# The gates' stationary one-hot tile, contiguous per token and made by eight comparisons

### Which function is being tuned?

```python
q = (x @ Wq).reshape(b, t, H, 2, DK)                 # H=4, K=8, NK=128, E=4096
s1, i1 = jax.lax.top_k(sim1, K)                      # sims of q1, q2 with two key tables
s2, i2 = jax.lax.top_k(sim2, K)
final_scores, pk_idx = jax.lax.top_k(all_scores, K)  # all_scores = s1 + s2
final_indices = take_along_axis(i1 * NK + i2, pk_idx)
hidden = silu(einsum('btd,bthkd->bthk', x, e_down[final_indices]))
hidden = hidden * relu(final_scores)
out = einsum('bthk,bthkd->btd', hidden, e_up[final_indices])
```

### What was edited?

`hot2` goes from groups of four interleaved tokens (the 128 weights of one matmul lie 4 elements apart) to 128 adjacent elements per token. One `tensor_tensor` comparison of 1,024 elements becomes eight `tensor_scalar` comparisons of 128, each with one float32 number per partition; those numbers are kept in a new float32 tile, `second`, so the merge's step 10 copies its rows with two instructions instead of one.

```diff
-        hot2 = sb("hot2", [P, 2, GH, P, GI], BF16)
+        hot2 = sb("hot2", [P, 2, GB, P], BF16)
...
+        second = sb("second", [P, ND, NG])
...
-        iota2 = sb("iota2", [P, P, GI], BF16)
+        iota2 = sb("iota2", [P, P], BF16)
...
-            pool.iota(iota2[:], pattern=[[1, P], [0, GI]], base=0, channel_multiplier=0,
+            pool.iota(iota2[:], pattern=[[1, P]], base=0, channel_multiplier=0,
...
-                    dve.tensor_copy(pick[:, t - 1, 0:2, :], lay_t[:, 0:2, :]).then_inc(merge_c, 1)
+                    dve.tensor_copy(pick[:, t - 1, 0:1, :], lay_t[:, 0:1, :])
+                    dve.tensor_copy(second[:, t - 1, :], lay_t[:, 1, :]).then_inc(merge_c, 1)
...
-                dve.tensor_tensor(hot2[:, n % 2, :, :, :], iota2[:].unsqueeze(1).to_broadcast([P, GH, P, GI]),
-                                  picks[:, 1, :].rearrange("p (h g) -> p h g", g=GI).unsqueeze(2).to_broadcast([P, GH, P, GI]), ALU.is_equal)
+                for g in range(GB):
+                    dve.tensor_scalar(hot2[:, n % 2, g, :], iota2[:], second[:, d, b * GB + g:b * GB + g + 1], None, ALU.is_equal)
...
-                        ins = pe.matmul(out[:, g, :], hot2[:, n % 2, g // GI, :, g % GI], hot1[:, n % 2, :, g // GI, k, :, g % GI],
+                        ins = pe.matmul(out[:, g, :], hot2[:, n % 2, g, :], hot1[:, n % 2, :, g // GI, k, :, g % GI],
```

### What did one profiled run look like?

The page is one execution under the profiler, slowest core; times in us unless marked ns, Lnnn a source line. Parts: engine busy times, 40 slices in busy tenths (PEclk is TensorE's granted clock), DMA queues, the critical chain, the costliest instruction groups (busy, mean ns, idle before and its releaser), DMA issues.

```text
span 490.4 us, 8848 instructions; the slowest of 8 cores (484.0 to 490.4 us)
## 1 busy us (share of the span) xinstructions
PE 422.4 (86%) x2365; PEld 373.4 (76%) x2365; DVE 427.6 (87%) x984; ACT 189.6 (39%) x475; POOL 296.2 (60%) x276
## 2 busy tenths in 40 slices
PE   5889579969999888887899995979999997879887
PEld 5889569969989566665677894879898995657665
DVE  2699999995769999999886899898897698999996
ACT  2324313323335354545532233233334263445551
POOL 4857993753756578887414334127647466888762
PEclk9798869989989999899999998789999899999889
DMA  7204221422113444456300313013211232443442
GB/s 200 93 3 128 86 87 43 138 73 86 45 53 105 113 125 130 128 137 182 97 2 1 128 45 129 2 44 132 83 60 50 83 96 64 121 138 109 135 129 86
DMA packets 21362, 45.26 MB, mean 92 GB/s; under 512 B 9334, under 2 KB 9974, under 8 KB 21312
## 3 DMA queue, kind: packets, MB, share of 16 engines
q1 hardware_dynamic: 11808, 37.27, 24.2%
q0 software_dynamic: 9504, 7.41, 6.1%
HBM read 70.82 MB, written 1.05 MB: 147 GB/s over the span
## 4 chain that ended last, share of the span: by engine, by line
PE 37%; DVE 30%; issue 23%; DMA 6%; ACT 3%; DVEq 1%; SPq 0%; ACTq 0%; POOL 0%; POOLq 0%
PE B L953 19%; PE O L1001 11%; DVE acc L803 5%; DVE rows L791 4%; DMA rows<-experts,idx 4%; PE O L953 4%; DVE hot L779 3%; DVE w L831 2%; DVE i L663 2%; DMA hid<-keys_t 2%; DVE v L654 1%; ACT w L478 1%; DVE s L710 1%; DVE pos L698 1%; DVE eq L765 1%
## 5 line engine op out<-in xcount | busy, mean ns | idle before, releaser
L953 PE MATMUL O<-w,hs 128*128 128x512 f32 x576 | 147.7, 412 | 23.8 <-DVE hs L816 14.3
L356 POOL TENSOR_TENSOR w<-raw,w 128x512 fp32r<-128x512 f32 x68 | 89.9, 1327 | 110.7 <-ACT w L478 110.3
L953 PEld LDWEIGHTS O<-w,hs 128*128 128x128 f32 x576 | 110.9, 198 | 59.4 <-issue 36.3
L953 PE MATMUL B<-xT,w 128*128 128x384 f32 x768 | 148.3, 351 | 0.0
L953 PEld LDWEIGHTS B<-xT,w 128*128 128x128 f32 x768 | 141.2, 199 | 0.0
L1001 PE MATMUL O<-hot 128*128 128x128 bf16 x576 | 72.1, 297 | 27.1 <-DVE hot L779 27.1
L377 POOL DMA_INDIRECT rows<-experts,idx x64 | 78.9, 1233 | 26.0 <-DVE acc L803 15.5
L1001 PEld LDWEIGHTS O<-hot 128*128 128x128 bf16 x576 | 64.6, 118 | 32.7 <-issue 32.0
L478 ACT CAST w<-raw 128x512 fp32r<-128x512 f32 x128 | 78.3, 616 | 18.1 <-DMA raw<-weights 18.1
L363 POOL TENSOR_TENSOR hs<-hid,hs 128x384 fp32r<-128x384 f32 x56 | 66.0, 1181 | 20.8 <-ACT hs L544 19.9
L791 DVE SCALAR_TENSOR_TENSOR rows<-rows,xs 128x512 f32<-128x512 f32 x66 | 71.2, 1078 | 0.0
(11 more groups left out here) (102 smaller groups left out, 396.7 us busy)
## 6 DMA issues: line engine op xcount, KB each, us to landing
raw<-weights SPq DMA_DIRECT2D x64, 512.0 KB
xres<-x SPq DMA_DIRECT2D x4, 256.0 KB, 5.7
hid<-query_weights SPq DMA_DIRECT2D x2, 512.0 KB, 7.5
rows<-last_expert POOLq DMA_DIRECT2D x2, 512.0 KB
rows<-experts,idx POOLq DMA_INDIRECT x64
y<-xres SPq DMA_DIRECT2D x4, 256.0 KB, 2.0
hid<-keys_t SPq DMA_DIRECT2D x2, 128.0 KB, 7.8
M<-w_c_model SPq DMA_DIRECT2D x1, 128.0 KB, 8.2
```

Of the source, the lines that this page charges most:

```text
L356: pool.tensor_tensor(slot[:, L, :], raw[:, n // 2 % NR, n % 2, :], slot[:, H, :].bitcast(F32), ALU.subtract).then_inc(split_pool, 1)
L953: ins = pe.matmul(out, lhs(a), rhs(b), start=first and k == 0, stop=last and k == 2)
```

### How long did it take before?

| | |
|---|---|
| time, median of 3 runs | 490.4 us (489.85 to 492.1) |
| span of the profiled execution | 490.4 us |
| PE busy | 422.4 us (86%) |
| DVE busy | 427.6 us (87%) |
| POOL busy | 296.2 us (60%) |
| 60 to 100 us: PE, DVE busy | 32.84, 39.27 of 40 us |
| 100 to 130 us: PE, DVE busy | 27.85, 22.13 of 30 us |
| chain that ended last: gate matmuls (L1001) | 11% of the span |

### What did the forecast say?

VectorE was taken to bound ten batches during the merge, TensorE about fourteen in the chain. A 13 us gain from shorter weight loads less 2 to 3 us on VectorE, net 11 us off, gave 479 us, range 465 to 496.

### What happened to the run time?

Run time went up by 3.0%.

The kernel took 505.19 us (median of 4 runs, 504.58 to 506.18) against 490.12 us before: the ratio is 1.0305, 95% interval 1.0276 to 1.0334, so 15 us were added. The forecast was 479 us.

A forecast was written before the change was run, and what follows sets the result against it.

The forecast's parts named there:

- The weight load sets the spacing of the gate matmuls.: Gate matmuls on TensorE: contiguous weights shorten the load, spacing 119 ns to near 80, 13 us over fourteen batches.
- Eight cost 0.64 to 1.2 us: little change.: VectorE's one-hot tile: eight comparisons of 128 elements take 0.64 to 1.2 us, replacing one of 0.68 us.
- Ten batches bound by VectorE, 0.2 to 0.3 us each.: While the next token tile is merged, VectorE is the limit; possible stalls charged there, 2 to 3 us together.
- Stalls: VectorE's one-hot tile: eight small comparisons offer more occasions to stall than one; 2 to 3 us over ten batches.
- The other side as it was named.: Load stays 117 ns, ten VectorE-bound batches each pay most of a 0.8 us stall: about 498 us; slower, chance 0.25.

The follow-up runs named there:

- one longer comparison of 1.13 us: Kernel after with its contiguous tile filled by one tensor_tensor of 1,024 elements instead of eight comparisons, second copy of step 10 undone: 501.54 us, ratio 1.0171.

### Why was the prediction wrong?

The forecast was a gain of 11 us, from a shorter weight load on TensorE at little cost on VectorE. The kernel lost 15 us.

**The cause of the loss.** It is the time that VectorE spends on making the one-hot tile of the weights: eight comparisons of 128 elements take 1.30 us undisturbed where the one of 1,024 took 0.60, in each of 24 batches (16.8 us), stalls make the tile longer still (8.7 us more over all batches), and TensorE gives nothing back. TensorE's wait for the one-hot tiles ahead of the gate batches grew by 14.8 us in the mean of the eight cores, nearly all of the 15. With one more comparison of 0.47 us a batch added to the kernel before, it lost 11.2 us, about that length 24 times. With the eight kept but comparing with constants, 0.82 us a batch, the kernel took 497.6 us, 6.7 us added in place of 15, so more than half of the loss went with their length: eight instructions are not by themselves what costs 15 us. With the old layout and the eight comparisons it took 511.43 us: the contiguous layout is not it either.

**"The weight load sets the spacing of the gate matmuls."** This is the step that failed first. The load lasted 117 ns and the spacing was 119 ns, and the prediction took the one for the cause of the other. With contiguous weights load and spacing stayed at 116 ns. What sets the spacing there is the other operand, whose 128 columns also lie four elements apart: with the moving columns adjacent as well the spacing fell to 55 ns, close to the 58 ns that the prediction had worked out from the dense product. The observation that 119 ns are too many for 128 columns was right; the operand was not. Two equal durations in pipelined rows do not tell which one waits for the other. The Trainium skill, TensorE: Matmul & The Clock Gate, section "Weight-path perf modes — Fast Weight Load (FWL) and DoubleRow", has the fast load read its chunks "packed or strided". No run here can show what the stride of the weights costs a load: the 117 ns strided and the 116 packed were both taken while the moving operand held the matmuls to that spacing.

**"Eight cost 0.64 to 1.2 us: little change."** The measured 1.30 us lies just above the range, and against 0.60 us undisturbed it is more than double, not a small change. The 80 ns from which the range was built came from instructions with a constant; these fetch a number per partition, which is 0.06 us more each (0.16 against 0.10 us in the run with constants). The Trainium skill, VectorE: DVE Perf Modes, in its section on the TRN2 errata, describes a fixed cost per instruction and asks for few large ones; its formula gives an estimate of 0.09 us for 128 elements at four a cycle, and the 0.10 us with constants agree. The prediction charged this length at nothing; it is 0.70 us a batch, 16.8 us in all.

**"Ten batches bound by VectorE, 0.2 to 0.3 us each."** This was all that the forecast charged VectorE, and both numbers were too small. The stretches from the first comparison to the sixth gate batch of each stage grew by 4.9 and 3.7 us. The other halves, taken for TensorE's alone, grew by 2.2 and 3.4 us. In stage 1 of the profiled cores two things show there. A gate batch that starts later leaves the product block behind it at a lower granted clock (5.79 us at a mean of 0.72 where it took 4.48 at 0.96). And one batch waits for VectorE outright, which it did in the kernel before already, where the prediction counted it as TensorE's: the wait grew from 5.3 to 7.4 us. A faster gate batch did not help either: with the moving columns adjacent, at a spacing of 55 ns, the one run took 507.87 us at a lower granted clock (0.83 to 0.85), and TensorE's wait for VectorE rose from 38.1 to 59.4 us.

**Stalls.** The prediction feared that eight instructions offer more occasions to stall, and charged 2 to 3 us for it. They do offer more: over 24 batches the tile met 8.7 us more of stalls with the eight, and 5.7 with the eight comparing with constants, while one longer comparison of 1.13 us met none more than before. Part of this only moves: VectorE's busy time as a whole grew by 5.5, 0.6 and 3.4 us more than the added length in these three.

So the count of instructions does not order the losses, but the kind of instruction does. Five max instructions added to the kernel before, 0.65 us a batch, none of which was ever stretched (223 ns at most), cost 7.0 us; one comparison of 0.47 us a batch added to it, of a kind that is stretched while GpSimd subtracts, cost 11.2. The intervals, 4.0 to 9.9 us for 15.6 us of work and 8.5 to 13.9 for 11.3, keep the two apart for each us of work. Over the stretches from the first comparison to the last gate batch of a stage both filled VectorE's idle time alike for their length (4.5 us for 11.3 and 6.8 for 15.6), so the difference lies in its busy time (14.5 and 14.2 us more). The max instructions stood behind the old comparison and the added comparison ahead of it; no run exchanged the places.

The reading is that VectorE and GpSimd take turns at something that comparisons need and max does not, so that GpSimd's turns fit under the max and not under the comparisons. The Trainium skill, SBUF — State Buffer, section "SBUF: two separate sides", states such a port pair, held exclusively for a whole instruction. The trace agrees: VectorE's old comparison took 1.79 us instead of 0.68 when a GpSimd subtraction of 1.29 us had started 0.05 us ahead of it (timeline before; start us, us, engine, line):

```profile
84.81 1.29 POOL L356 TENSOR_TENSOR w<-raw,w 128x512 fp32r<-128x512 f32 x1 [3.68 <-ACT w L478]
84.86 1.79 DVE L769 TENSOR_TENSOR hot<-iota,pick 128x1024 bf16<-128x1024 bf16 x1
```

GpSimd's work was not taken away in any run, so how much of the 15 us the turns alone make stays open.

**The other side as it was named.** "The weight load stays at 117 ns, 498 us" had the right premise, that TensorE gains nothing. It priced VectorE's share at one more stall of 0.8 us in ten batches, 8 us, and the length at nothing; the kernel lost 15.

### What carries over to other kernels?

Find out which operand sets a matmul's spacing before rearranging one: here, with adjacent weights, changing the moving operand's stride moved it, and changing the weights' stride under a strided moving operand did not. Before splitting one VectorE instruction into several, take the spacing of small instructions with the same kind of operand (constant or number per partition) from a trace, and multiply by all batches, not only by those in which VectorE looks like the limit. Where GpSimd works beside it, a microsecond of VectorE is not worth the same for every instruction: 0.65 us of max cost less than 0.47 us of comparison.

### What did the runs show of the hardware that was not expected?

- With moving columns four elements apart, the gate batch took the same time at both levels of the clock: from its first matmul to the next block 2.69 us at a granted 0.50 and 2.70 us at 1.00. With adjacent columns it was 2.47 us at 0.50 and 1.33 us at 1.00. The stride cost little at 1.2 GHz and half of the speed at 2.4 GHz.
- The 55 ns agree with the gap of a single matmul that the Trainium skill, TensorE: Matmul & The Clock Gate, section "Back-to-back issue gap", has for 128 columns (56 ns as an estimate from its formula). The 81 ns of the same section for a stream with weight loads were undercut here, and the measurement decides.
- A comparison of two bf16 operands over 1,024 elements took 0.60 us when the repeated operand keeps four neighbours adjacent, and 1.13 us when one element is repeated along the innermost dimension.
